# Batch attention: the reciprocals of the softmax sums move from VectorE to ScalarE, as exp(-ln Z), with two buffers of sums

### What does this kernel compute?

```python
Q = (x @ Wq.T + bq).reshape(B, S, H, dk)      # B=32, S=256, H=16, dk=8
K = (x @ Wk.T + bk).reshape(B, S, H, dk)
V = (x @ Wv.T + bv).reshape(B, S, H, dk)
scores = jnp.einsum('bqhd,bkhd->hbqk', Q, K)
attn = jax.nn.softmax(scores, axis=1)         # over the 32 sequences
heads = jnp.einsum('hbqk,bkhd->bqhd', attn, V).reshape(B, S, dm)
return heads @ Wo.T + bo
```

### What does the change do?

ScalarE takes the logarithm of `Z` into `lnZ`, then the exponential of its negative into `R`, within unit u for unit u-2, after the second of the eight exponentials. VectorE's reciprocal is gone. `Z` has two buffers; a sum waits for the logarithm that read its buffer two units earlier. A new semaphore `b_ln` counts the logarithms. The last two units' reciprocals follow the sweep.

```diff
-            Z = sb("Z", [P, P], F32, ph)
+            Z = sb("Z", [P, 2, P], F32, ph)
+            lnZ = sb("lnZ", [P, P], F32, ph)
@@ VectorE
                     dve.wait_ge(b_exp, NBG * v + NBG)
-                    if i == 0 and (not isinstance(v, int) or v >= 1):
-                        dve.wait_ge(b_r, v)
+                    if i == 0 and v >= 2:
+                        dve.wait_ge(b_ln, v - 1)
                     q = slice(i * P // 2, (i + 1) * P // 2)
-                    dve.tensor_reduce(Z[:, q], Ex[:, j, q, :], AX.X, ALU.add).then_inc(b_sum, 1)
-
-                def inverse(v, j):
-                    dve.wait_ge(b_sum, 2 * v + 2)
-                    if not isinstance(v, int) or v >= 2:
-                        dve.wait_ge(b_norm, v - 1)
-                    dve.reciprocal(R[:, j % 2, :], Z[:]).then_inc(b_r, 1)
+                    dve.tensor_reduce(Z[:, j % 2, q], Ex[:, j, q, :], AX.X, ALU.add).then_inc(b_sum, 1)
@@ VectorE, body and end: the calls of inverse are gone
@@ ScalarE
+                def inverse(v):
+
+                    act.wait_ge(b_sum, 2 * v + 2)
+                    if v >= 1:
+                        act.wait_ge(b_r, v)
+                    act.activation(lnZ[:], Z[:, v % 2, :], ACT.Ln).then_inc(b_ln, 1)
+                    if v >= 2:
+                        act.wait_ge(b_norm, v - 1)
+                    act.wait_ge(b_ln, v + 1)
+                    act.activation(R[:, v % 2, :], lnZ[:], ACT.Exp, scale=-1.0).then_inc(b_r, 1)
...
                                            ACT.Exp).then_inc(b_exp, 1)
+                            if g == 1 and u >= 2:
+                                inverse(u - 2)
                             if g == 5 and j % 2 == 0 and started(h, 1):
                                 evac(h - 1, j // 2, 0)
...
                 sweep(H, body)
+                inverse(4 * H - 2)
+                inverse(4 * H - 1)
```

More of the change, by code:

```diff
@@ L574, in layer_kernel @@
             b_r = sem("b_r")
+            b_ln = sem("b_ln")
             b_norm = sem("b_norm")
@@ L810, in body @@
                             half_sum(v, vj, 1)
-                            inverse(v, vj)
                 def choose_rows():
@@ L844, in _ @@
                 half_sum(last, 3, 1)
-                inverse(last, 3)
             @block.scalar
```

### What did one profiled run look like?

How to read it: one execution, slowest core, us unless ns; L and a number is a source line. 1 busy time by engine, 2 the same in 40 slices (tenths; PEclk the granted TensorE clock), 3 DMA queues, 4 the chain that set the end, 5 groups by cost and what they waited for, 6 DMA issues and landing times. The chain is left out here.

```text
span 1669.9 us, 41351 instructions
## 1 busy us (share of the span) xinstructions
PE 1389.8 (83%) x14738; PEld 1084.5 (65%) x14739; DVE 1093.9 (66%) x1833; ACT 722.7 (43%) x1565; POOL 1057.6 (63%) x827
## 2 busy tenths in 40 slices
PE   7849999999999999996199948888878589999970
PEld 5636666666666666664199947666556489999970
DVE  5558999999999999995466634644633323333329
ACT  7715555555555555553044415622233234444430
POOL 7614888888888888888344435545777634444440
PEclk9959999999999999998599978989999789999995
DMA  7962333333333333310632234201111112222218
GB/s 229 304 189 69 82 90 90 89 88 84 84 84 86 85 84 84 84 27 16 191 102 90 91 123 145 70 21 33 40 42 42 40 58 64 66 66 66 63 57 294
DMA packets 113324, 155.15 MB, mean 93 GB/s; under 512 B 18080, under 2 KB 84896, under 8 KB 108576
## 3 DMA queue, kind: packets, MB, share of 16 engines
q1 hardware_dynamic: 88352, 115.03, 24.4%
q0 software_dynamic: 13600, 28.45, 5.2%
q10 hardware_dynamic: 11232, 9.73, 1.8%
HBM read 95.33 MB, written 57.82 MB: 92 GB/s over the span
## 5 line engine op out<-in xcount | busy, mean ns | idle before, releaser
L913 POOL TENSOR_TENSOR V<-Ex,R 128x4096 f32<-128x4096 f32 x64 | 475.7, 7432 | 74.4 <-DVE R L793 74.3
L871 ACT ACTIVATE Ex<-pB 128x512 f32<-128x512 f32 x512 | 303.9, 596 | 267.8 <-PE pB L682 258.4
L771 DVE TENSOR_REDUCE mg<-pA 128x128 f32<-128x2048 f32 x128 | 288.8, 2257 | 10.8 <-PE pA L665 10.8
L787 DVE TENSOR_REDUCE Z<-Ex 128x64 f32<-128x2048 f32 x128 | 290.7, 2273 | 3.3 <-ACT Ex L871 3.1
L682 PEld LDWEIGHTS pB<-qk 72*128 72x128 bf16 x2048 | 157.4, 97 | 123.1 <-issue 1.5
L1067 POOL DMA_INDIRECT y_d<-x1yb,x1xb x136 | 129.8, 954 | 155.4 <-DVE x1yb L1182 84.8
L682 PE MATMUL pB<-qk 72*128 72x128 bf16 x2048 | 198.7, 219 | 0.0
L677 PE MATMUL pB<-mh,identb 128*128 128x512 bf16 x512 | 197.1, 385 | 0.2
L677 PE MATMUL pB<-ml,identb 128*128 128x512 bf16 x512 | 194.0, 379 | 0.0
L692 PE MATMUL pO<-V,Vh 128*8 128x128 f32 x4096 | 161.5, 278 | 14.0 <-POOL V L913 14.0
L665 PE MATMUL pA<-qk 72*128 72x128 bf16 x2048 | 140.6, 223 | 37.0 <-DVE mg L771 37.0
(11 more groups left out here) (250 smaller groups left out, 2268.8 us busy)
## 6 DMA issues: line engine op xcount, KB each, us to landing
qk<-qs_d SPq DMA_DIRECT2D x96, 192.0 KB
qk<-ks_d SPq DMA_DIRECT2D x96, 192.0 KB
x1xb<-xs_d SPq DMA_DIRECT2D x136, 64.5 KB, 1.6
f_ye<-y_d SPq DMA_DIRECT2D x16, 512.0 KB, 4.0
qs_d<-parts SPq DMA_DIRECT2D x16, 384.0 KB, 3.0
ks_d<-parts SPq DMA_DIRECT2D x16, 384.0 KB, 3.2
x0xb<-xs_d SPq DMA_DIRECT2D x72, 64.5 KB, 1.9
xn_d<-xn SPq DMA_DIRECT2D x16, 258.0 KB, 3.3
```

The source lines that it names most:

```text
L771: dve.tensor_reduce(mg[:, :, g], pA[:].rearrange("p b q -> p q b"), AX.X, ALU.max).then_inc(b_red, 1)
L787: dve.tensor_reduce(Z[:, q], Ex[:, j, q, :], AX.X, ALU.add).then_inc(b_sum, 1)
L871: act.activation(Ex[:, j, :, BG * g:BG * (g + 1)], pB[:, g % 2, :, :].rearrange("p b q -> p q b"), ACT.Exp).then_inc(b_exp, 1)
L913: pool.tensor_tensor(En[:, j % 2, :, :].rearrange("p b q -> p q b"), Ex[:, j, :, :], R[:, j % 2, :].unsqueeze(2).broadcast_to([P, P, B]), ...
```

### How fast was the old version?

| | value |
|---|---|
| time, median of 3 runs | 1663.55 us |
| time of the profiled execution | 1671.73 us |
| its span | 1669.9 us |
| share of the span: TensorE matmul, VectorE, GpSimd, ScalarE | 83%, 66%, 63%, 43% |
| attention stage, first and last reciprocal | 145.5 and 775.0 us |
| from 260 to 780 us (520 us): VectorE, TensorE matmul, GpSimd, ScalarE busy | 509.19, 491.64, 457.54, 276.12 us |
| granted TensorE clock there | 1.00 |

### What happened to the run time?

The edit cost 2.5% of the run time.

The changed kernel takes 1707.03 us (median of 10 runs, 1700.36 to 1712.66) against 1664.27 us for the kernel before in the same comparison (10 runs): the ratio is 1.0252, 95% interval 1.0226 to 1.0277. It is slower by 2.5%, about 43 us. The profiled execution took 1708.92 us, its span is 1707.2 us. From the first to the last reciprocal of the attention stage pass 669.8 us (148.7 to 818.5), 40.3 us more than the 629.5 us before, so the loss lies in this stage. The granted TensorE clock from 260 to 780 us is 1.00, as before.

The account below looks back on a forecast made before the run. VectorE was taken as the bound at 10.17 us a unit; without its reciprocal TensorE binds at 10.17 - 0.39 = 9.78 us. Over about 62 units that saves 24 us or a little more: 1638 us, range 1628 to 1760.

Parts of the forecast that it names:

- VectorE set the pace before, and the change takes the reciprocal's 0.95 us a unit off it: Attention stage: VectorE, busy 509.19 of 520 us, is the bound; its unit falls from 10.17 to about 9.2 to 9.3 us.
- TensorE then bounds the unit at 9.78 us, for 24 us in all: Attention stage: TensorE's unit is 10.17 - 0.39 = 9.78 us; over about 62 units 24 us, a little more if gaps close.
- The two activations fit, with 0.8 us to spare for GpSimd: ScalarE: two activations, about 0.35 us each; GpSimd ends at 11.3 us, the matmuls reading it come at 12.1.
- Likeliest is one table for both: ScalarE in the attention stage: logarithm and exponentials share one table, giving 1638 us.
- the other case: ScalarE: exponentials and logarithm get different tables, two loads of 1283 ns a unit, about 1752 us; two chances in five.
- The way to slower, two loads a unit: ScalarE's loads bring the reciprocal at about 6.4 us, GpSimd ends at 13.9; unit at least 11.6 us, about 1752 us.

### Why was the prediction wrong?

**The main cause.** The automatic placement put a table load of 1283 ns ahead of the logarithm and another ahead of the exponential that follows it, 128 loads in 64 units. They fill ScalarE between the second and the third of the eight exponentials of each unit. The third exponential reads one of the two banks of `pB` into which TensorE puts scores, and TensorE can't begin its fifth group of scores before that bank is free. So a unit takes 10.81 us instead of 10.17, which over 62 units is 40 of the 43 us. With the loads gone and nothing else changed, the kernel took 1644.15 us against 1672.36 us of the kernel before beside it (ratio 0.983). With two loads a unit put back behind the reciprocal, where they delay the bank but not the reciprocal, it took 1705.19 against 1662.95 us (1.026), as much as the change itself (1.025).

**VectorE set the pace before, and the change takes the reciprocal's 0.95 us a unit off it: right.** Without the loads VectorE waits 14.9 us for TensorE in 41 units from 300 to 700 us, 0.36 us each. That leaves 9.70 - 0.36 = 9.34 us for its own work, where 9.2 to 9.3 was said.

**TensorE then bounds the unit at 9.78 us, for 24 us in all: right where there are no loads, with the gain a little too small.** That kernel has 9.70 us a unit and gained 28 us. The sum took TensorE's wait for VectorE's maxima as the idle time in the trace, 0.39 us a unit. The kernel before in one unit:

```profile
523.70 0.62 PE L692 MATMUL pO<-V,Vh 128*8 128x128 f32 x16
...
524.73 1.07 PE L665 MATMUL pA<-qk 72*128 72x128 bf16 x16 [0.41 <-DVE mg L771]
```

From the start of these products with V to the start of the scores behind them pass 1.03 us. In the kernel without loads, where nothing holds TensorE there, the same step takes 0.56 us (527.03 to 527.59), less than the 0.62 us for which the products are shown busy. So the wait was worth 0.47 us a unit, the whole of 10.17 - 9.70, and no other gap is needed.

**The two activations fit, with 0.8 us to spare for GpSimd: right where there are no loads.** From the start of the logarithm to the end of the exponential passed 0.70 us there. GpSimd's product ended at 526.50 + 7.49 = 533.99 us and the products that read it began at 534.75, 0.76 us later; TensorE waits nowhere for GpSimd from 300 to 700 us.

**"Likeliest is one table for both", so no loads in the stage and 1638 us: this is the step that failed.** It decided the sign, and no row bore on it: the kernel before ran no logarithm, so its trace could not show which table the placement would take for it. The prediction gave the other case two chances in five and still made its point value the favourable one. The Trainium skill ("ScalarE: Activation LUTs", section "Table sets: the hidden batching unit") states that a logarithm and then an exponential need one load, since one set has both. The trace of the changed kernel shows two loads for that pair each time, so the rule did not hold for the automatic placement here; it held when that set was loaded by hand, with one load ahead of the whole stage. The measurement decides: a table with both functions exists, and the automatic placement still put in two loads a unit. Which tables these brought the trace does not name.

**The way to slower, two loads a unit, was named, but its price was too high and its path was not the one that binds: 11.6 us a unit and 1752 us, where 10.81 us and 1707 us came.** The prediction followed only the late reciprocal: over GpSimd's product to the products with V, which it took as fixed 2.32 us behind the unit's first matmul. In the changed kernel they slid to 524.50 - 521.42 = 3.08 us. TensorE begins a unit with work that doesn't need GpSimd, so products that come late don't push back the first matmul of their own unit, only that of the next one. The loop from products to products therefore spans two units, and its length is divided by two. Added up that way, products to the next unit's first matmul (7.37 us, 525.06 to 532.43 in the kernel without loads, where the bank is free in time), to the end of the second exponential (3.03), to the reciprocal (3.28), hand-over (0.15), GpSimd (7.38) and hand-over (0.05) make 21.26 us for two units, 10.63 each. This is an estimate; its other terms are from rows of the changed kernel. The same kind of sum fitted the kernel with a single load a unit, ahead of the logarithm: 19.99 us worked out, 20.00 measured. The path that bound was not in the prediction at all: the third exponential waits behind both loads, TensorE's fifth group starts 528.28 - 521.42 = 6.86 us behind the unit's first matmul instead of 5.75 (522.74 to 528.49 us without loads), and 3.96 us of its work follow, 10.82 us in all. That the late reciprocal alone would give 10.63 us, with two loads and the bank free in time, was worked out and not run.

### What carries over to other kernels?

Before work moves to ScalarE under another function, settle which table each function will be run from. Here that decided the sign: with all functions of the stage in one table, loaded once by hand, the change went from 2.5% slower to 1.7% faster. Work that is inserted into an engine with a fixed order delays two things, its own result and all that stands behind it: price both, and don't take the larger wait in the trace for the one that sets the pace. Read what a wait is worth from start to start of the work around it, as idle time read beside pipelined matmuls comes out too small (0.39 us against 0.47 here). And where a late input meets a pipeline that can slide, add up the whole loop over as many units as it spans before dividing.

### What did the runs show of the hardware?

What a load cost depended on its place and on how many there were. One load in each unit cost about nothing behind the reciprocal (1645.19 us against 1644.15 with none) and 17.6 us ahead of it (1661.74). Two cost the same in both places tried, one each ahead of the logarithm and of its exponential, or both behind the reciprocal: from the first to the last reciprocal of the stage pass 600.0 us without loads, 669.8 us in the changed kernel and 670.2 us with both loads behind the reciprocal, 70 us more.

A load of the table that was already in place took its full time too: the load ahead of the logarithm, with the stage in one table, is in the trace 64 times at 1283 ns. Of two such loads in direct succession only one a unit stands in the trace, 64 for 128 written.

A load cost its 1283 ns and next to nothing beside it: from the start of the first instruction behind the second exponential to the reciprocal's end the changed kernel needed 3.28 us (524.46 to 527.74), the one without loads 0.70 us (525.66 to 526.36); the difference is 2.58 us, twice 1.29. The Trainium skill ("ScalarE: Activation LUTs", section "What ACT_TABLE_LOAD costs") gives about 1283 ns for the load, with which the trace agrees, and about 1380 ns of drain beside it, 2.66 us for each switch. Here two loads together cost 2.58 us; two loads of different tables behind the reciprocal also took 2.58 us, from 525.01 to the next exponential at 527.59. No such drain appears; the measurement decides for this kernel.
